# One fused attention and mixture-of-experts kernel: vector-engine work of the last shared piece in another order, table work one expert further ahead, x's first loads behind a semaphore

**Trace summary.** How to read it: one execution, slowest core, us unless ns; L and a number is a source line. 1 busy time by engine, 2 the same in 40 slices (tenths; PEclk the granted TensorE clock), 3 DMA queues, 4 the chain that set the end, 5 groups by cost and what they waited for, 6 DMA issues and landing times.

```text
span 1012.6 us, 15845 instructions
## 1 busy us (share of the span) xinstructions
PE 982.0 (97%) x5534; PEld 870.0 (86%) x5534; DVE 712.8 (70%) x1446; ACT 551.0 (54%) x1024; POOL 439.1 (43%) x414
## 2 busy tenths in 40 slices
PE   7899999999989999999999999999999999999994
PEld 4688788788878888899999999999999989889894
DVE  6766556356678877777777778778878777777651
ACT  4763353353223666666565656666665555655652
POOL 2202002002012656556665655666565665565432
PEclk9999999999999999999999999999999999999998
DMA  9301200101116588777878777887877777778743
GB/s 311 113 1 39 89 19 22 63 1 63 51 59 198 150 196 190 159 164 190 182 172 171 179 184 171 189 184 174 179 182 172 196 170 202 173 192 175 207 100 47
DMA packets 81697, 143.75 MB, mean 142 GB/s; under 512 B 7720, under 2 KB 42792, under 8 KB 81616
## 3 DMA queue, kind: packets, MB, share of 16 engines
q0 software_dynamic: 23264, 53.90, 29.7%
q1 hardware_dynamic: 57776, 87.77, 27.5%
q10 hardware_dynamic: 576, 1.05, 0.3%
HBM read 107.94 MB, written 34.75 MB: 141 GB/s over the span
## 4 chain that ended last, share of the span: by engine, by line
PE 83%; DVE 9%; ACT 4%; issue 3%; DMA 1%; POOL 0%; DVEq 0%; POOLq 0%; ACTq 0%
PE bank L1655 22%; PE bank L1656 22%; PE bank L1657 22%; PE bank L1975 4%; PE bank L1922 4%; PE bank L1675 2%; PE bank L1832 1%; PE bank L2001 1%; PE bank L2000 1%; DVE e_full L1100 1%; ACT e_full L720 1%; PE bank L1754 1%; ACT ehT L995 1%; DVE stats L1132 1%; DMA ctx_sb<-in_ctx 1%
## 5 line engine op out<-in xcount | busy, mean ns | idle before, releaser
L618 POOL DMA_INDIRECT out<-ys,add_idx x115 | 272.0, 2365 | 193.0 <-ACT ys L962 167.7
L1655 PE MATMUL bank<-eT,e_full 128*128 128x384 f32 (+11 forms) x512 | 177.9, 348 | 0.0
L1657 PE MATMUL bank<-eT,e_full 128*128 128x384 f32 (+11 forms) x512 | 175.4, 343 | 0.0
L1656 PE MATMUL bank<-eT,e_full 128*128 128x384 f32 (+11 forms) x512 | 175.4, 343 | 0.0
L600 POOL DMA_INDIRECT eg<-xn_rows,idx x96 | 105.1, 1095 | 48.4 <-POOL idx L595 21.4
L1655 PE MATMUL bank<-e_down,ehT 128*128 128x512 f32 (+1 forms) x288 | 113.5, 394 | 1.9 <-DVE ehT L1584 1.9
L1656 PE MATMUL bank<-e_down,ehT 128*128 128x512 f32 (+1 forms) x288 | 112.7, 391 | 0.0
L1657 PE MATMUL bank<-e_down,ehT 128*128 128x512 f32 (+1 forms) x288 | 112.4, 390 | 0.0
L1656 PEld LDWEIGHTS bank<-eT,e_full 128*128 128x128 f32 x512 | 96.4, 188 | 2.2
L1655 PEld LDWEIGHTS bank<-eT,e_full 128*128 128x128 f32 x512 | 96.2, 188 | 2.3
L1657 PEld LDWEIGHTS bank<-eT,e_full 128*128 128x128 f32 x512 | 96.2, 188 | 1.1
(11 more groups left out here) (245 smaller groups left out, 2256.5 us busy)
## 6 DMA issues: line engine op xcount, KB each, us to landing
raw<-in_L_ffn_w_gate SPq DMA_DIRECT2D x32, 704.0 KB, 6.0
raw<-in_L_ffn_w_up SPq DMA_DIRECT2D x32, 704.0 KB, 4.4
raw<-in_L_ffn_w_down SPq DMA_DIRECT2D x32, 512.0 KB, 4.7
raw<-in_L_ffn_w_down SPq DMA_DIRECT2D x32, 192.0 KB, 5.0
out<-x_sb SPq DMA_DIRECT2D x16, 256.0 KB, 2.0
xn_rows<-xn SPq DMA_DIRECT2D x14, 256.0 KB, 2.0
x_sb<-in_x SPq DMA_DIRECT2D x3, 1024.0 KB, 9.8
ctx_sb<-in_ctx SPq DMA_DIRECT2D x4, 512.0 KB, 3.9
```

The source lines that it names most:

```text
L618: pool.indirect_dma_start(out=out_rows, in_=ys[j][0:rows, :], in_offset=None, out_offset=bass.IndirectOffsetOnAxis(ap=add_of(q, j)[0:rows, ...
L1655: pe.matmul(ps, lhs[0], rhs[0], start=start, stop=False)
L1656: pe.matmul(ps, lhs[0], rhs[1], start=False, stop=False)
L1657: return pe.matmul(ps, lhs[1], rhs[0], start=False, stop=stop)
```

**Timings so far.**

| | before |
|---|---|
| time, median of 3 runs | 1013.56 us (1011.84 to 1013.94) |
| the profiled execution: time / span | 1014.35 / 1012.6 us |
| TensorE busy | 982.0 us, 97% |
| VectorE busy | 712.8 us, 70% |
| ScalarE busy | 551.0 us, 54% |
| GpSimd busy | 439.1 us, 43% |
| chain that ended last | PE 83%, DVE 9%, ACT 4%, issue 3%, DMA 1% |
| mean granted TensorE clock | 0.993 of full speed |
| TensorE's one wait for the context's transfer | 1.1 us, up to 6.02 us |

**Computes.**

```python
x = x + tanh(g_xattn[0]) * xattn(layernorm(x), ctx)          # x: 4 x 512 x 512, ctx: 4 x 512 x 256
h = layernorm(x).reshape(-1, 512)                             # 2048 rows
scores = softmax(h @ wg_router.T); topk_w, topk_idx = top_k(scores, 6)     # 32 experts
# rows of expert e, at most 768 of them, gathered to xe[e]; F = 352
ye = einsum('ecf,efd->ecd', silu(xe @ w_gate) * (xe @ w_up), w_down)
y  = sum over the row's six experts of ye * topk_w / sum(topk_w)
sh = silu(h @ ws_gate) * (h @ ws_up) @ ws_down                # shared expert, width 704
out = x + tanh(g_ffn[0]) * (y + sh)
```

**Patch.** ScalarE's four loads of x tiles wait for the memset that the first warm-up matmuls also wait for, and one warm-up matmul goes. In the last shared piece VectorE runs `choose_weights` ahead of h of tile 0, `place` behind it, `order_experts` behind h of tile 1, and h of tiles 2 and 3 ahead of `table_values` of experts 0 and 1. The three operations that tell whether rows are left over become `rows_beyond` and move behind `table_values(3, 1)`. In the experts, `table_values` runs five experts ahead (expert 0 makes both 4 and 5), `fill_table` four ahead and later in the expert, and `finish_tables` runs in odd experts, behind `h_lo(1, n)`.

```diff
--- before.py
+++ after.py
@@ -685,6 +685,7 @@
 
         @block.scalar
         def _(act):
+            act.wait_ge(dense_ready, 1)
             for lt in range(LT):
                 act.dma_start(x_sb[:, lt, :], x_rows[lt * P:(lt + 1) * P, :]).then_inc(x_tile_in[lt], 16)
 
@@ -1312,13 +1313,17 @@
                         link(dve.scalar_tensor_tensor(key[:], key[:], keys[:, k + 7:k + 8], key[:], ALU.is_lt, ALU.mult))
                 link(dve.tensor_copy(S["keys_i"][:], keys[:]))
                 dve.tensor_scalar(S["order"][:], S["keys_i"][:], E - 1, None, ALU.bitwise_and).then_inc(order_ready, 1)
-                link(dve.tensor_tensor(S["over"][:], keys[:], most_key[:], ALU.subtract))
+
+            def rows_beyond():
+
+                link(dve.tensor_tensor(S["over"][:], S["keys"][:], most_key[:], ALU.subtract))
                 link(dve.tensor_reduce(S["most"][:], S["over"][:], AX, ALU.max))
                 dve.tensor_scalar(S["most_i"][:], S["most"][:], 0.0, None, ALU.max).then_inc(most_ready, 1)
-                dve.wait_ge(order_ready, 1)
 
             def table_values(e, par):
 
+                if e == 0:
+                    dve.wait_ge(order_ready, 1)
                 expert = expert_at(dve, e)
                 if e:
                     dve.wait_ge(vals_done, e)
@@ -1521,19 +1526,19 @@
             last = B - 1
             best_last(3)
             choose_mask(last)
+            choose_weights(last)
             shared_h(last, 0)
             shared_h_lo(last, 0)
-            order_experts()
             place()
             shared_h(last, 1)
+            order_experts()
             shared_h_lo(last, 1)
-            choose_weights(last)
+            shared_h(last, 2)
             dve.wait_ge(routed, B)
             table_values(0, 0)
-            shared_h(last, 2)
             shared_h_lo(last, 2)
+            shared_h(last, 3)
             table_values(1, 1)
-            shared_h(last, 3)
             shared_h_lo(last, 3)
             shared_h(last, 4)
             finish_tables(0)
@@ -1553,6 +1558,7 @@
             add_shared(last, 3)
             expert_weight_lo(0, 0, DOWN)
             table_values(3, 1)
+            rows_beyond()
 
             def dve_expert(e, q, left, i):
 
@@ -1593,8 +1599,10 @@
                         expert_weight_lo(e + 1, 1 - q, p)
 
                 def next_values():
-                    if e + 4 < E:
-                        table_values(e + 4, q)
+                    if e == 0:
+                        table_values(4, 0)
+                    if e + 5 < E:
+                        table_values(e + 5, 1 - q)
 
                 def body(n):
                     make_eh(0, n)
@@ -1603,8 +1611,6 @@
                         eT_lo_part(e + 1, 1 - q, 1)
                     h_lo(0, n)
                     weights(GATE)
-                    if left == 2 and q == 0 and e:
-                        finish_tables(i + 1)
                     make_eh(1, n)
                     if left:
                         eT_lo_part(e + 1, 1 - q, 2)
@@ -1615,6 +1621,8 @@
                     h_lo(1, n)
                     if e == 0:
                         finish_tables(1)
+                    elif q and e < E - 4:
+                        finish_tables(i + 2)
                     add_rest(n)
                     make_rest(n)
                     make_pair(n)
@@ -1662,7 +1670,7 @@
                     pe.matmul(bank[7][:], A["dense"][:, 0:P], A["dense"][:, P:P + L], start=True, stop=True)
 
             pe.wait_ge(dense_ready, 1)
-            keep_clock(7)
+            keep_clock(6)
             pe.wait_ge(consts_done, 7)
             def unit_free(u):
                 if u >= 2:
@@ -2004,8 +2012,6 @@
 
                 def body(n, blocks):
                     gate_up_T(0, n)
-                    if 0 < e < E - 3:
-                        fill_table(e + 3, 1 - q, i + 1 + q)
                     if left:
                         turn_e(e + 1, 0)
                         turn_e(e + 1, 1)
@@ -2017,6 +2023,11 @@
                         turn_e(e + 1, 2)
                         if q and e + 1 < HALVED:
                             turn_halves(e + 1, i + 1)
+                    if e == 1:
+                        fill_table(4, 0, 2)
+                        fill_table(5, 1, 2)
+                    elif 1 < e < E - 4:
+                        fill_table(e + 4, q, i + 2)
                     gate_up_rest(n)
                     gate_up_pair(n)
                     if left:
```

**Predicted.** TensorE, busy 97% of the span, was taken as the bound, so only its waits or slow stretches could be won. Terms -4.2 - 1.0 - 0.4 + 3.0 + 1.1 = -1.5 gave 1012.0 us, range 1008.0 to 1014.3.

**After the run.** Faster: a run takes 0.59% less time than it did.

| | before | after |
|---|---|---|
| time, median of 6 runs | 1013.75 us (1011.84 to 1015.25) | 1007.46 us (1006.16 to 1008.73) |
| ratio to before | | 0.9941, 95% interval 0.9931 to 0.9951 |
| profiled execution: time / span | 1014.35 / 1012.6 us | 1006.16 / 1004.4 us |
| mean granted TensorE clock of the profiled execution | 0.993 | 0.996 |
| chain that ended last: TensorE / VectorE | 83% / 9% | 91% / 4% |

The change makes the kernel 6.3 us (0.59%) faster. The two profiled executions lie 8.2 us apart, more than the medians: the one of after is the fastest of its six, the one of before lies 0.6 us over its median.

What follows compares the result with a forecast made beforehand.

Steps and rivals of the forecast that it cites:

- its terms for this part: Table part: table-value waits gone -1.0 us, new wait in expert 1 +3.0, possible clock fall behind it +1.1.
- the case that the wait in expert 1 does not appear: Expert 1: without the new wait for ScalarE's scaling, the kernel takes near 1008 us.
- The wait for h of tile 2: Last shared piece: TensorE's 2.6 us wait and 1.6 us of slower matmuls behind it go, 4.2 us won.
- The new wait in expert 1: Second gate/up tile: expert 0's second table delays half_sum and ScalarE's scaling; TensorE waits about 3.0 us.
- The clock behind that wait: Expert 1: if the clock falls behind the new wait, about 1.5 us more; counted as 1.1.
- the slower case: Late VectorE also delays expert 1's h and rows: second wait and slow stretch, unpacking adds tenths; 1015.5 us; slower 0.15.
- The late experts: Four short TensorE waits for table values, 1.6 us in all, go with values one expert earlier; counted 1.0 us.
- about even: Experts: moving the unpacking to odd experts neither gains nor loses notably; no term in the sum.
- The start: Kernel start: context's transfer no longer shares queues with x; of a 1.1 us wait, 0.4 us counted as won.
- either simple reason: Late experts' gain: unpacking left its place ahead of `make_eh(1)`, or values and fills run further ahead; no chances given.

Runs made afterwards that it cites:

- the last two kernels: Against before: the table part of the change alone, 1012.45 us, ratio 0.9990; x's loads behind the memset alone, 1012.50 us, ratio 0.9991.

**Why the prediction was wrong.**

The forecast was 1012.0 us with a range from 1008.0 to 1014.3; the kernel took 1007.46 us, 6.3 us less than before (ratio 0.9941, 0.9931 to 0.9951). The main cause of the outcome is the new order of VectorE's work in the last shared piece: alone it took the kernel to 1009.31 us, ratio 0.9951, 4.8 us faster. The other two parts brought about 0.8 us each when done alone, with intervals that reach no change (table part 0.9976 to 1.0004, x's loads 0.9980 to 1.0002). That small number of the table part is a large gain and a large loss side by side (6.4 us won in the late experts of its trace, 5.7 lost in expert 1), and the prediction had the loss about right and the gain far too small: its terms for this part add up to 3.1 us slower (-1.0 + 3.0 + 1.1). The time lies near the 1008 us named for the case that the wait in expert 1 does not appear, but that wait did appear.

- **The wait for h of tile 2: right.** Forecast 4.2 us, from a wait of 2.6 us and eight matmuls at the lower clock behind it. With the new order alone both are gone (granted clock of 280 to 300 us 1.00, before 0.91), and the third gate/up product of expert 0 starts 4.56 us earlier. Had only the wait gone and not the slow stretch, it would have been about 2.9. In the whole change that h is done at 281.85 us, some 4 us before TensorE asks for it, where 5 were forecast.
- **The new wait in expert 1: right, to a few tenths.** Forecast: half_sum stands behind a second table, the scaling behind that, and TensorE waits about 3.0 us. The profile of after shows 2.76 us for exactly that scaling; with the second table behind half_sum instead, the wait is gone and the kernel takes 1003.14 us. The second wait of the slower case (expert 1's own h and rows late) did not come: behind 200 us TensorE's list has no other wait.
- **The clock behind that wait: right as far as the runs can tell.** The prediction charged 1.1 us for a fall that might come. In the profiled execution of after the clock did not fall behind 2.76 us of waiting; in two other kernels with the same wait (3.2 us with the unpacking put back, 3.4 us with the table part alone) it fell and cost 1.6 us each. Taking the wait away made the median 4.3 us shorter (5.2 by the ratios) where the trace holds 2.8. That the remainder is the clock is inferred from the mean clocks: among the runs of after the slowest (1008.73 us) has the lowest mean clock (0.992) and the fastest (1006.16 us) the highest (0.996).
- **The late experts: this is the step that failed.** The prediction counted 1.0 us for the four waits for table values (1.6 us in the list) and put the move of the unpacking to odd experts at nothing ("about even"). From expert 20 to the end the traces draw 6.4 us further apart (products of the same expert, start against start), 0.4 of which is a fill that was merely done earlier, in expert 1. Three things were overlooked. The list of before also had five waits of 0.4 us for the last low part of h (`ehT`), in experts 20, 22, 24, 26 and 28; the waits for table values come right behind the first four of these experts. A listed wait understates its price: the one of 0.38 us set TensorE back 0.54 us, and a pair of waits, listed as 0.38 and 0.32 us, set the next expert back by 1.14. And they have one root. In even experts VectorE unpacked for 1.75 us ahead of `make_eh(1)` (771.91 to 773.65 us in expert 20, where its input was ready at 772.37), so ScalarE's chain to the last part of h started some 1.3 us late, the last down product waited, VectorE's tail ended late, and the next fill waited for the tail. Moving only the unpacking took the `ehT` waits away and won 0.9 to 1.0 us at each of experts 21, 23 and 25, which bears this out. Why it starts at expert 20 was not tested; there TensorE's tiles are down from 448 rows to 384 and an expert takes it about 20.5 us where expert 1 took 23, while unpacking and table stay as long for VectorE. With 6.0 us here in place of 1.0 the sum of the prediction, 1012.0, would have been 1007.0.
- **The start: 0.4 us forecast, 0.9 measured in the trace of the whole** (1.2 with this part alone). The context's eight transposes start at 4.85 us instead of 6.02. Part of it is given back at once to the router's weights, for which TensorE waits 1.8 us in this execution (0.6 us in the one with this part alone).

Which edit of the table part removes the late waits was not what either simple reason says. Moving the unpacking alone, later in the same expert, removes them and brings waits of 2.1 and 0.9 us for gathered rows, because GpSimd needs the unpacked row numbers (its copy waited 4.2 us for them); the time was unchanged, 0.9995 (0.9986 to 1.0005). Putting the unpacking back while values and fills stay an expert ahead also keeps nearly all of them away (one of 0.4 us), but the fill then waits 0.2 us and more for the bank to be copied, and that kernel takes 1010.42 us. The change has both, one expert further ahead and off the early part of the expert, and the gain is smaller with only one of them: from expert 1 to 31 the trace wins 5.9 us on before with the change, 3.4 with the unpacking put back and 1.6 with the unpacking moved alone. Not tried: the fill behind the turns without the values ahead, so how much of the second case is the fill's place and how much the values' lead stays open. The slow loss of 0.5 us between experts 1 and 20 belongs to the table part (with that part alone the trace is behind before's by 5.80 us at expert 1 and 6.28 at expert 20; with the new order alone it stays 4.57 ahead); what makes it was not looked into.

**What to carry to other kernels.**

When a list of waits shows many short ones that recur every other iteration, look for the piece of work that is done only in those iterations and follow its chain; price the waits from start to start, not by the list. Work that only later iterations need is best placed where nothing of this iteration queues behind it, but its own consumer must be checked as well: here the same move was worth nothing until it had an expert of lead. And doubling such work once, to gain that lead, belongs behind the last result that another engine waits for: with the second table behind half_sum the kernel took 1003.14 us instead of 1007.46.

**What the runs showed of the hardware.**

Whether TensorE's granted clock falls behind a wait was not decided by the length of the wait alone. Behind 2.64 us it was at the lower of its two levels (1.2 instead of 2.4 GHz) in the profiled execution of before, for eight matmuls, and it fell as well in the three other profiled executions that keep this wait (2.62 to 2.63 us). For the new wait in expert 1 it did not fall behind 2.76 us in after, and did behind 3.21 and 3.40 us in two other kernels. Where it fell it was either down with the first matmul behind the wait or came down some 0.5 to 1.1 us after the restart: with 3.21 us the matmuls start 0.20 us apart up to 345.28, 0.68 us behind the restart at 344.60, and 0.37 us apart from 345.62 on. The Trainium skill, "TensorE: Matmul & The Clock Gate", section "What's actually happening", says that the window of activity by which the gate decides runs freely and does not start with the kernel, so that the point of transition varies; these waits agree, in that the fall came at different points behind waits of nearly the same length. A cost of this kind is best counted as a share of the executions. The times point the same way, without a trace to each: of the 19 executions of before beside the last two kernels, the five with a mean clock of 0.996 took 1010.90 to 1011.63 us and the others 1012.62 to 1015.26, while the four with the new order alone, where the wait is gone, lie within 0.9 us.
